# V of three batches, with a third of the fourth batch's context rows in the free columns of each stationary tile

## Chip, cores and metric

One core of a Trainium2 chip runs the kernel. The metric is device time in microseconds (us) of one execution, as the median of several runs.

## What is computed

The input x has 32 batches of 128 tokens by 128 features; each batch has a context of 77 rows by 256 features. Four blocks follow one another, each added to x through a tanh gate: cross attention with 16 heads of 64, a quantized feed-forward block with a depthwise convolution, a patch "depool" block, and a mixture of eight experts (top 2). The change touches the cross attention alone. Cut to what matters:

```python
kv = jnp.einsum('bmc,cf->bmf', context, Wkv)      # context: 32 x 77 x 256
k, v = jnp.split(kv, 2, axis=-1)                  # v: 32 x 77 x 1024
k, v = (_split_heads(k), _split_heads(v))         # 16 heads of 64
k = jnp.concatenate((nk, k), axis=-2)             # a null row joins the 77
v = jnp.concatenate((nv, v), axis=-2)
sim = jnp.einsum('bhid,bhjd->bhij', q * scale, k)
out = jnp.einsum('bhij,bhjd->bhid', jax.nn.softmax(sim, axis=-1), v)
```

## The kernel before

The main part is one stream of slots. A slot has a number s = 4b + q: batch b, quarter q of its heads (four heads). Groups g of four batches (GB = 4) run from -2 to 8, so that stages which work ahead or behind can share the same slots. Each engine has its own `slot` function, and the order of the calls in it is the order of that engine's instructions. Nothing but semaphores (the dictionary `m`) ties the engines together.

TensorE (PE) in slot s does, in this order: the scores of quarter q (L716), the transposes of the probabilities of slot s-2 (L724), in q = 1 the transpose for the expert gate (L730), in q = 2 the transpose of the quantized rows xq (L734), probabilities times V of slot s-3 (L743), **the V product of the next batch** (lines 748 to 756), in q = 1 the second feed-forward product (L760), in q = 3 the patch block's products (L767 to L777), the product G for one head of the next group (the key side, 128x308 wide), in q = 0 the transposes of q3 (L793), in q = 1 the context transposes of eight batches ahead (L810) and the gate product (L814), in q = 2 the transpose of h1 (L821), the convolution taps (three products of 512 columns, each split in three) and the transpose of h3 (L832), in q = 3 the output product (L840).

Every wide product is made by `split3` (L690): three fp32r products, low by high (L693), high by low (L694), high by high (L695; the records of the three carry names of both operands). The V product multiplies the 77 context rows of one batch (stationary, `ctxv_hi`/`ctxv_lo`, 2 x 128 rows by 77 columns) with 256 columns of Wv: two chunks of the contraction times three, so six matmuls for one quarter of one batch. Its result lies in the bank `VO`, columns 0 to 255; the other half, `AT`, takes the attention result. So there are 4 V products per batch, 16 per group, 128 in all.

ScalarE (ACT) copies each V result to `V` (L966), after the attention copy to `attnT` (L961) and before the copy `xsT` for the gate (L971, q = 1), the tanh (L975, q = 3), the copy of G (L981), and `q3T` (L986, q = 0). GpSimd (POOL) copies the context rows of one batch from `ctxT_hi`/`ctxT_lo` into `ctxv_hi`/`ctxv_lo` (L549, two casts in q = 1 of each batch), in front of an indirect DMA (L577) and the chain L557 to L562 for the third normalization in q = 2, whose result VectorE (DVE) needs for h3 (L1135). The quantized rows xq come from DVE's chain in q = 1: L1196 (after the product L760), L1127, L1132, L1213 to L1217.

`V` holds two batches, `ffn` four buffers of 512 columns (conv, tanh, act2, z3). After the last batches the experts follow (from L858 on).

Of the kernel before, what the change touches and what calls it, by code (L numbers as in the profile page):

```python
# [43 lines left out]
def build(nc, a, out):  # L44
# [21 lines left out]
    POWERS = 12  # L66
    CT_LAST = B


# [6 lines left out]
    with ctx:  # L76
# [11 lines left out]
        ctxT_lo = sb("ctxT_lo", [128, 2, CC, GB * J], F32R)  # L88
        ctxv_hi = sb("ctxv_hi", [128, 2, CC, J], F32R)
        ctxv_lo = sb("ctxv_lo", [128, 2, CC, J], F32R)  # L90
        tap_hi = sb("tap_hi", [128, 3, F], F32R)
# [38 lines left out]
        probsT = sb("probsT", [JN, 2, QH, S])  # L130
        V = sb("V", [JN, 2, H, DH])
        rden = sb("rden", [128, 2, QH])
# [55 lines left out]
        def part(n):  # L188
# [16 lines left out]
        eW2 = flat[:, E * (FF + FFC):E * (2 * FF + FFC)].rearrange("p (e c d) -> p e c d", e=E, c=FFC)  # L205
        wv = ffn[:, :, :].rearrange("p (c a) n -> p c (a n)", c=CC)
        eq = ffn[:, :, :].rearrange("p a n -> p (a n)")[:, 0:16 * J].bitcast(BF16).rearrange(
            "p (t j) -> p t j", t=32)
        at_most = ffn[0:1, :, :].rearrange("p a n -> p (a n)")[:, 0:TILES * E].rearrange("p (t e) -> p t e", e=E)
        at_most_n = ffn[0:1, :, :].rearrange("p a n -> p (a n)")[:, TILES * E:2 * TILES * E].rearrange("p (t e) -> p t e", e=E)  # L210
        tile_f = ffn[0:1, :, :].rearrange("p a n -> p (a n)")[:, 2 * TILES * E:2 * TILES * E + 6 * TILES].rearrange("p (i t) -> p i t", i=6)
        len_i = sb("len_i", [128, J], I32)
        len_f = sb("len_f", [128, J])
        len_sum = sb("len_sum", [128, J])
        len_wrap = sb("len_wrap", [128, J])
        token_no = sb("token_no", [128, 32])
# [22 lines left out]
        def results_at(of, i=0):  # L239
# [5 lines left out]
        ffn_flat = ffn[:, :, :].rearrange("p a n -> p (a n)")  # L245
        ctx_flat = ctxT_hi[:, :, :, :].bitcast(F32).rearrange("p a c j -> p (a c j)")
        w_out_flat = w_out[:, :, :].rearrange("p c d -> p (c d)")
        yg = [results_at(wv_flat), results_at(wv_flat, 1), results_at(attnT_flat), results_at(attnT_flat, 1),
              results_at(ffn_flat), results_at(ffn_flat, 1), results_at(ctx_flat), results_at(w_out_flat)]

# [85 lines left out]
        def upto(n, last):  # L336
            return min(n, last) if isinstance(n, int) else n

        def back(b, q, k, d):

            return b + (q - d) // 4, (q - d) % 4, (k + (q - d) // 4) % 4
# [15 lines left out]

        SMALL = 15
        LEN_LOADS = 4
# [3 lines left out]
        def _(sp):  # L363
# [14 lines left out]
            n = NULL_LOADS + 2  # L378
            for dst, src in (
# [91 lines left out]
        def _(pool):  # L471
# [22 lines left out]
            while k < POWERS:  # L494
# [21 lines left out]
            def slot(g, k, q, b, s):  # L516
                if isinstance(b, int) and b == B + 1 and q == 0:

                    pool.wait_ge(m["V_done"], 4 * B)
# [10 lines left out]
                if q == 1:  # L530
                    if valid(b - 2):
                        rstd(b - 2, var2, r2, m["rs2"], m["c_pool2"], mv2[:, 1:2], LN_EPS, m["st2"])
                    if b == 1:
                        pool.wait_ge(ld["x0"], 16)
                        pool.wait_ge(ld["x1"], 16)
                        pool.wait_ge(shift_ready, 1)
                    if valid(b - 1):
                        need(pool, m["x2_ready"], b - 1)
                        pool.tensor_tensor(xb[:, :], x_res[:, b - 1, :], ln_shift[:, :], ALU.add)\
                            .then_inc(m["xb_ready"], 1)  # L540
                    if valid(b + 2):

                        grp = g + (k + 2) // 4
                        kk = (k + 2) % 4
                        need(pool, m["cThi_ready"], b + 3)
                        need(pool, m["cTlo_ready"], b + 3)
                        need(pool, m["V_done"], 4 * (b + 1))
                        for to, of in ((ctxv_hi, ctxT_hi), (ctxv_lo, ctxT_lo)):
                            pool.tensor_copy(to[:, k % 2, :, :], of[:, grp % 2, :, kk * J:kk * J + J].bitcast(F32))\  # L549
                                .then_inc(m["cv_ready"], 1)  # L550
# [73 lines left out]
        def _(pe):  # L624
# [33 lines left out]
            pe.wait_ge(main_ready, 1)  # L658
            pe.wait_ge(prep_pool, 16 + POWERS + 6)

# [36 lines left out]
            def slot(g, k, q, b, s):  # L697
# [37 lines left out]
                if valid(s - 3, 4 * B):  # L735
                    t = s - 3
                    bt, qt, kt = back(b, q, k, 3)
                    need(pe, m["pT_ready"], t + 1)
                    need(pe, m["V_ready"], upto(s + 4, 4 * B))
                    need(pe, m["oT_ready"], t)  # L740
                    for i in range(QH):
                        half_of = DH * (i % 2)
                        mm = pe.matmul(AT[half_of:half_of + DH, S * (i // 2):S * (i // 2) + S], V[:, kt % 2, QH * qt + i, :],  # L743
                                       probsT[:, t % 2, i, :], start=True, stop=True)
                    mm.then_inc(m["oT_done"], 1)
                if s == -4:
                    pe.wait_ge(prep_split, 2)
                if valid(b + 1):
                    need(pe, m["cv_ready"], 2 * (b + 2))
                    need(pe, m["V_ready"], s + 4)  # L750
                    need(pe, m["oT_ready"], s - 3)
                    for c in range(CC):
                        mm = split3(VO[0:J, 0:QH * DH], ctxv_hi[:, (k + 1) % 2, c, :], ctxv_lo[:, (k + 1) % 2, c, :],
                                    wv_hi[:, c, QH * DH * q:QH * DH * (q + 1)], wv_lo[:, c, QH * DH * q:QH * DH * (q + 1)],
                                    c == 0, c == CC - 1)
# [133 lines left out]
        def _(act):  # L889
# [42 lines left out]
            def slot(g, k, q, b, s):  # L932
# [22 lines left out]
                if valid(s - 3, 4 * B):  # L955
                    t = s - 3
                    bt, qt, kt = back(b, q, k, 3)
                    need(act, m["oT_done"], t + 1)
                    need(act, m["V_done"], upto(s + 5, 4 * B))
# [3 lines left out]
                if valid(b + 1):  # L963
                    need(act, m["V_done"], s + 5)
                    need(act, m["oT_done"], s - 3)
                    act.activation(V[0:J, (k + 1) % 2, QH * q:QH * q + QH, :],  # L966
                                   VO[0:J, 0:QH * DH].rearrange("p (h d) -> p h d", h=QH), ACT.Copy).then_inc(m["V_ready"], 1)
                if q == 1 and valid(b - 4):
# [19 lines left out]
                if q == 1 and (not isinstance(b, int) or 0 <= b + 8 < CT_LAST):  # L988
                    need(act, m["cT_done"], b + 9)
                    need(act, m["G_done"], 16 * (g + 1))  # L990
                    need(act, m["cv_ready"], upto(2 * (b + 1), 2 * B))
                    act.activation(ctxT_hi[:, g % 2, :, k * J:k * J + J],
# [50 lines left out]
        def _(dve):  # L1043
# [93 lines left out]
            def slot(g, k, q, b, s):  # L1137
# [212 lines left out]
            dve.wait_ge(m["G_done"], 16 * NG)  # L1350
            dve.wait_ge(m["V_done"], 4 * B)
            no_of = tile_no[:, :].unsqueeze(2).broadcast_to([1, TILES, E])
# [85 lines left out]
```

## Time and profile before

| | us |
|---|---|
| median of 3 runs | 914.38 |
| lowest, highest | 913.20, 918.55 |
| the profiled execution's own time | 919.71 |
| its span from the first to the last instruction | 917.9 |

The page's rows give busy time and share of the span of each engine. A busy TensorE is not one at its peak: matmuls overlap, and the record of one lasts longer than the distance to the next. What a matmul costs is therefore read from the starts of those that follow one another. The granted TensorE clock is 1.00 (2.4 GHz) where nothing holds it back and 0.5 is 1.2 GHz. The idle time in brackets stands ahead of an instruction, with the instruction that released it.

### The profile page before, as it was taken

Reading aid. Unit: us, or ns where it says so; the run is one execution under the profiler, and the core shown is the slowest. Engines: PE = TensorE matmul, PEld = TensorE weight load, DVE = VectorE, ACT = ScalarE, POOL = GpSimd, SP = SyncE. Lnnn points to the kernel's source line nnn. Section 1 sums busy time; section 2 is a strip of 40 time slices with the busy share of each in tenths; the row PEclk is TensorE's granted clock in tenths of the full one; section 3 lists DMA queues with packets and bytes.
Section 4 is the critical chain, followed back from the end, with each engine's and each line's share of the span. In section 5 each row is a group of like instructions: output and inputs, shape, how many; then the busy total and the mean of one; then the engine's idle time right before and its main releaser. Section 6 shows DMA issues by size and latency. Waiting matters only on the chain.

```text
span 917.9 us, 23881 instructions
## 1 busy us (share of the span) xinstructions
PE 810.0 (88%) x6244; PEld 691.5 (75%) x6244; DVE 620.0 (68%) x2437; ACT 547.8 (60%) x2177; POOL 423.1 (46%) x848
## 2 busy tenths in 40 slices
PE   6899999999999999999999999998863289999970
PEld 6888887888888788888788888776642189999960
DVE  2845777777777777777777777776775535555537
ACT  4576676767677666667676767665531056666640
POOL 3012346544556554556654455564455234444440
PEclk9899999999999999999999999988875599999995
DMA  5410000000000000000000000000061112222218
GB/s 178 134 47 9 8 11 19 16 18 15 14 14 17 21 15 17 15 14 17 18 14 14 11 11 11 14 13 15 13 211 35 44 47 63 63 61 61 65 58 264
DMA packets 44416, 39.11 MB, mean 43 GB/s; under 512 B 10705, under 2 KB 38219, under 8 KB 44235
## 3 DMA queue, kind: packets, MB, share of 16 engines
q1 hardware_dynamic: 34296, 23.91, 9.2%
q0 software_dynamic: 4352, 8.95, 3.0%
q10 hardware_dynamic: 5664, 5.02, 1.7%
q8 instruction: 45, 0.74, 0.3%
q14 instruction: 59, 0.48, 0.2%
HBM read 25.74 MB, written 12.12 MB: 41 GB/s over the span
## 4 chain that ended last, share of the span: by engine, by line
PE 77%; DVE 12%; issue 4%; DMA 2%; POOL 2%; ACT 2%; SPq 0%; DVEq 0%; POOLq 0%; ACTq 0%
PE bank L693 11%; PE bank L694 9%; PE bank L695 9%; PE bank L866 8%; PE bank L743 8%; PE bank L876 7%; PE bank L716 6%; PE bank L840 5%; PE bank L724 5%; DVE x_res L1414 2%; DVE z L1216 1%; DVE raw_x L1127 1%; PE bank L734 1%; PE bank L767 1%; PE bank L858 1%
## 5 line engine op out<-in xcount | busy, mean ns | idle before, releaser
L952 ACT ACTIVATE probs<-bank,neg_top 128x78 f32<-128x78 f32 x512 | 157.9, 321 | 5.6 <-DVE neg_top L1153 4.8
L513 POOL TENSOR_SCALAR var_x<-mv_x 128x1 f32<-128x1 f32 x96 | 33.1, 345 | 272.4 <-DVE mv_x L1132 271.4
L938 ACT ACTIVATE probsT<-bank 78x512 f32<-78x512 f32 x128 | 76.1, 595 | 126.3 <-PE bank L724 126.2
L590 POOL DMA_INDIRECT ye_d<-ye,row_out x72 | 70.3, 976 | 97.1 <-DVE row_out L1395 92.2
L952 ACT ACTIVATION_READ_ACCUMULATOR probs<-bank,neg_top 128x1 f32 x512 | 103.4, 202 | 0.0
L1153 DVE TENSOR_REDUCE neg_top<-bank 128x4 f32<-128x312 f32 x128 | 59.6, 466 | 60.3 <-PE bank L716 59.8
L716 PE MATMUL bank<-G,hT 128*128 128x312 f32 x256 | 93.7, 448 | 0.5 <-ACT G L981 0.5
L743 PE MATMUL bank<-probsT,V 78*64 78x128 f32 x1024 | 85.6, 289 | 1.5 <-ACT V L966 1.1
L866 PE MATMUL bank<-xtT,w_now 128*128 128x128 f32 x576 | 82.5, 287 | 3.9 <-issue 2.2
L693 PE MATMUL bank<-ctxT_hi,A_lo 128*128 128x308 f32 x256 | 83.6, 327 | 1.3 <-DVE ctxT_lo L1220 1.3
L1023 ACT ACTIVATE hbT<-bank,w_now 128x128 f32<-128x128 f32 x288 | 81.8, 372 | 0.7 <-PE bank L866 0.5
L693 PE MATMUL bank<-wv_hi,ctxv_lo 128*77 128x256 f32 x256 | 80.1, 313 | 0.2 <-ACT V L966 0.2
L724 PEld LDWEIGHTS bank<-ident,probs 128*78 128x78 f32 x512 | 58.4, 119 | 29.0 <-DVE probs L1163 1.6
L866 PEld LDWEIGHTS bank<-xtT,w_now 128*128 128x128 f32 x576 | 71.2, 194 | 11.5 <-issue 6.1
L694 PE MATMUL bank<-ctxT_lo,A_hi 128*128 128x308 f32 x256 | 78.7, 308 | 0.0
L695 PE MATMUL bank<-ctxT_hi,A_hi 128*128 128x308 f32 x256 | 78.6, 307 | 0.0
L724 PE MATMUL bank<-ident,probs 128*78 128x128 f32 x512 | 77.9, 275 | 0.1
L577 POOL DMA_INDIRECT xe_d<-xs,row_now x64 | 70.8, 1107 | 14.7 <-issue 12.0
L876 PE MATMUL bank<-w_now,hbT 128*128 128x128 f32 x576 | 76.1, 275 | 0.1
L1376 DVE COPY w_now<-G 128x516 f32 x72 | 31.7, 441 | 64.4 <-PE bank L866 62.0
L695 PE MATMUL bank<-wv_hi,ctxv_hi 128*77 128x256 f32 x256 | 72.4, 283 | 0.0
L743 PEld LDWEIGHTS bank<-probsT,V 78*64 78x64 f32 x1024 | 54.3, 138 | 23.8 <-issue 20.6
(234 smaller groups left out, 2225.8 us busy)
## 6 DMA issues: line engine op xcount, KB each, us to landing
xt<-xe_d SPq DMA_DIRECT2D x72, 64.5 KB, 1.8
patch<-ctx SPq DMA_DIRECT2D x34, 77.0 KB
rows<-ctx SPq DMA_DIRECT2D x30, 77.0 KB
G<-L_ffn_W SPq DMA_DIRECT2D x1, 2048.0 KB, 8.5
out<-x_res SPq DMA_DIRECT2D x8, 256.0 KB, 3.3
ye_d<-ye,row_out POOLq DMA_INDIRECT x72
G<-L_xattn_Wkv SPq DMA_DIRECT2D x1, 1024.0 KB, 6.5
ffn<-L_xattn_Wkv SPq DMA_DIRECT2D x1, 1024.0 KB, 9.7
```

Source lines behind the costliest of these rows:

```text
L577: pool.indirect_dma_start(xe_d, bass.IndirectOffsetOnAxis(ap=row_now[:, o, q:q + 1], axis=0), xs[:, o, q, :], None).then_inc(m[f"scattered ...
L693: pe.matmul(o, w_lo, x_hi, start=first, stop=False)
L694: pe.matmul(o, w_hi, x_lo, start=False, stop=False)
L695: return pe.matmul(o, w_hi, x_hi, start=False, stop=last)
L716: pe.matmul(SC[s % 2][:, 0:QH * JN], hT[:, k % 2, :], G[:, g % 2, k, QH * q:QH * q + QH, :].rearrange("p h j -> p (h j)"), start=True, sto ...
L724: mm = pe.transpose(PT[0:JN, 128 * i:128 * i + 128], probs[:, t % 3, i, :], ident[:, :])
L743: mm = pe.matmul(AT[half_of:half_of + DH, S * (i // 2):S * (i // 2) + S], V[:, kt % 2, QH * qt + i, :], probsT[:, t % 2, i, :], start=True ...
L866: mm = pe.matmul(bank[2 + j % 2][:, 128 * c:128 * c + 128], w1_now[:, j % 4, 128 * c:128 * c + 128], xtT[:, j % 2, :], start=True, stop=True)
L876: mm = pe.matmul(bank[6 + j % 2][:, 0:D], hbT[:, (j + 2) % 4, c, :], w2_now[:, j % 2, c, :], start=(c == 0), stop=(c == FFC - 1))
L938: act.activation(probsT[:, t % 2, :, :].rearrange("p h s -> p (h s)"), PT[0:JN, :], ACT.Copy)\
L952: ins = act.activation(probs[:, s % 3, i, :], SC[s % 2][:, JN * i:JN * i + JN], ACT.Exp, bias=neg_top[:, s % 2, i:i + 1], accum_out=den[:, ...
L1023: ins = act.activation(hbT[:, (j + 3) % 4, c, :], bank[2 + (j + 1) % 2][:, 128 * c:128 * c + 128], ACT.Relu, bias=w1_now[:, (j + 3) % 4, F ...
```

## The change

The stationary side has 128 columns and a batch fills 77. The change puts a part of the fourth batch of a group into columns 96 to 127 of each of the other three: rows 0 to 31, 32 to 63, 64 to 76. So the V products run for three batches a group, 4 quarters each: twelve for sixteen, 96 in all. The slot q = 2 has none any more; q = 0, 1 and 3 have one each.

- PE: the six matmuls of a V product have 128 stationary columns for 77.
- ACT: each V product is copied out by two instructions: 77 partitions to the batch's `V`, and partitions 96 onwards (32, 32 or 13) to the fourth batch's.
- POOL: four casts for each of three batches (two of 154 elements per partition, two of 64 or 26) for two casts in each of four; two more memsets of 512 elements per partition at the start. The casts now wait for the contexts of the whole group.
- `V` holds four batches, so the null row is loaded by four small DMAs for two, on SP's queue, ahead of the other small loads.
- `ffn` shrinks to two buffers: act2 overwrites tanh, z3 overwrites conv, with a wait more for DVE's conv (on q_ready) and for ACT's tanh (on z_ready). Tables kept in `ffn` move to `attnT` and `V`; two expert result buffers move.

```diff
-        ctxv_hi = sb("ctxv_hi", [128, 2, CC, J], F32R)
+        ctxv_hi = sb("ctxv_hi", [128, 2, CC, 128], F32R)
-        V = sb("V", [JN, 2, H, DH])
+        V = sb("V", [JN, 4, H, DH])
-        ffn = sb("ffn", [128, 4, F])
-        conv, tanh_c, act2, z3 = (ffn[:, i, :] for i in range(4))
+        ffn = sb("ffn", [128, 2, F])
+        conv, tanh_c, act2, z3 = (ffn[:, i, :] for i in (0, 1, 1, 0))
...
+        def third_rows(c):
+            return min(32, J - 32 * c)
+        def v_jobs(s):
+            b, q = s // 4, s % 4
+            return min(max(3 * (b + 1) + (1, 2, 2, 3)[q], 0), V_JOBS)
+        def v_job(b, q):
+            n = 3 * (b + 1) + (0, 1, None, 2)[q]
+            return n, n // 12, n // 4 % 3, n % 4
...
+            for i in range(4):
                 sp.dma_start(V[J:JN, i, :, :], nk[1:2, :]...).then_inc(ld["small"], 16)
...
+            step(pool.memset(ctxv_hi[:, :, :, :].bitcast(F32), 0.0))
+            step(pool.memset(ctxv_lo[:, :, :, :].bitcast(F32), 0.0))
...
-                    if valid(b + 2):
+                    if valid(b + 2) and (k + 2) % 4 < 3:
...
+                        need(pool, m["cThi_ready"], 4 * grp + 4)
+                        need(pool, m["V_done"], 4 * (x - 1))
                         for to, of in ((ctxv_hi, ctxT_hi), (ctxv_lo, ctxT_lo)):
+                            pool.tensor_copy(to[:, x % 2, :, 0:J], of[..., c * J:c * J + J])
+                            pool.tensor_copy(to[:, x % 2, :, 96:96 + r], of[..., 3 * J + 32 * c:3 * J + 32 * c + r])
...
-                if valid(b + 1):
+                if valid(b + 1) and q != 2:
+                    n, gv, cv, qv = v_job(b, q)
+                    x = 3 * gv + cv
+                    need(pe, m["cv_ready"], 4 * (x + 1))
+                    need(pe, m["V_ready"], n)
                     for c in range(CC):
-                        mm = split3(VO[0:J, 0:QH * DH], ctxv_hi[:, (k + 1) % 2, c, :], ...
+                        mm = split3(VO[:, 0:QH * DH], ctxv_hi[:, x % 2, c, :], ...
...
+                    act.activation(V[0:J, x % 2, QH * qv:QH * qv + QH, :],
+                                   VO[0:J, 0:QH * DH]..., ACT.Copy)
+                    act.activation(V[32 * cv:32 * cv + r, 2 + gv % 2, QH * qv:QH * qv + QH, :],
+                                   VO[96:96 + r, 0:QH * DH]..., ACT.Copy).then_inc(m["V_ready"], 1)
...
+                    need(act, m["z_ready"], b - 2)
                     act.activation(tanh_c, conv, ACT.Tanh, scale=0.5)
...
+                    need(dve, m["q_ready"], b - 2)
                     dve.tensor_tensor(conv, T1[:, :], conv_b[:, :], ALU.add)
```

## Rows read from the trace of the kernel before

**Rows 1.** Busy time by stretch (us from the span's start), granted clock, DMA share, GB/s.
```profile
core 0: us, PE busy (x) PEld busy (x) DVE busy (x) ACT busy (x) POOL busy (x), PEclk, DMA share, GB/s
400.00:440.00 40.00, 39.05 (x311) 32.78 (x310) 30.68 (x128) 27.59 (x116) 22.51 (x47) 1.00 0.06 16
```
**Rows 2.** Timeline of PE, the scores that open slots: two with q = 0.
```profile
349.97 0.69 PE L716 MATMUL bank<-G,hT 128*128 128x312 f32 x2
...
369.79 0.69 PE L716 MATMUL bank<-G,hT 128*128 128x312 f32 x2
```
**Rows 3.** Timeline of PE, q = 0 to 2 of a steady batch (merged, x is the count).
```profile
411.38 0.34 PE L693 MATMUL bank<-wv_hi,ctxv_lo 128*77 128x256 f32 x1
411.56 0.28 PE L694 MATMUL bank<-wv_lo,ctxv_hi 128*77 128x256 f32 x1
...
412.15 0.30 PE L693 MATMUL bank<-ctxT_hi,A_lo 128*128 128x308 f32 x1
...
415.82 0.40 PE L760 MATMUL bank<-w2q,q3T 128*128 128x128 bf16 x4
...
417.09 0.35 PE L814 MATMUL bank<-w_gate,xsT 128*128 128x8 f32 x2
...
418.98 0.33 PE L734 MATMUL bank<-ident,xq 128*128 128x128 f32 x1 [0.47 <-DVE xq L1217]
```
**Rows 4.** Groups by shape: count | busy us, mean ns of one | idle before, releasers.
```profile
L840 PEld LDWEIGHTS bank<-w_out,attnT 128*128 128x128 f32 x512 | 60.4, 192 | 0.0
L695 PEld LDWEIGHTS bank<-wv_hi,ctxv_hi 128*77 128x77 f32 x256 | 37.6, 147 | 0.0
...
L1299 DVE SCALAR_TENSOR_TENSOR ffn<-ffn 128x512 f32<-128x512 f32 x32 | 22.1, 691 | 1.3 <-ACT ffn L975 0.9 <-issue 0.3
```
**Rows 5.** Timeline of all engines in q = 3: the output product's sixteen.
```profile
407.95 1.95 PE L840 MATMUL bank<-w_out,attnT 128*128 128x128 f32 x16
```
**Rows 6.** Timeline of ACT in the same q = 0 and q = 1.
```profile
410.90 0.59 ACT L938 ACTIVATE probsT<-bank 78x512 f32<-78x512 f32 x1 [2.32 <-PE bank L724]
...
413.38 0.39 ACT L966 ACTIVATE V<-bank 77x256 f32<-77x256 f32 x1
413.64 0.45 ACT L981 ACTIVATE G<-bank 128x308 f32<-128x308 f32 x1
...
416.72 0.28 ACT L971 ACTIVATE xsT<-bank 128x128 f32<-128x128 f32 x1
```
**Rows 7.** Timeline of POOL in the same q = 1.
```profile
416.99 0.31 POOL L549 CAST ctxv_lo<-ctxT_lo 128x154 fp32r<-128x154 f32 x1
417.47 1.11 POOL L577 DMA_INDIRECT xe_d<-xs,row_now  x1 [0.17 <-issue]
418.61 0.34 POOL L557 TENSOR_SCALAR var_x<-mv_x 128x1 f32<-128x1 f32 x1
```
**Rows 8.** Timeline of all engines, q = 2 and 3 of the batch before.
```profile
401.74 0.35 DVE L1135 TENSOR_SCALAR h<-x_res,mv_x,rstd_x 128x128 f32<-128x128 f32 x1 [1.15 <-POOL rstd_x L562]
...
403.84 0.27 PE L832 MATMUL bank<-ident,h 128*128 128x128 f32 x1
...
404.67 0.48 DVE L1153 TENSOR_REDUCE neg_top<-bank 128x4 f32<-128x312 f32 x1 [1.26 <-PE bank L716]
```
**Rows 9.** Timeline of PE in batch 28 (no G product any more), q = 1.
```profile
595.89 0.39 PE L814 MATMUL bank<-w_gate,xsT 128*128 128x8 f32 x2 [1.41 <-ACT xsT L971]
```
**Rows 10.** The same in batch 29, q = 1 and 2.
```profile
614.16 0.60 PE L814 MATMUL bank<-w_gate,xsT 128*128 128x8 f32 x2 [1.66 <-ACT xsT L971]
614.61 1.39 PE L716 MATMUL bank<-G,hT 128*128 128x312 f32 x2
...
620.86 0.39 PE L693 MATMUL bank<-tap_hi,xqT_lo 128*128 128x512 f32 x1
```
**Rows 11.** Timelines of SP's queue and of POOL in the opening stretch.
```profile
5.89 0.59 SPq L377 DMA_DIRECT2D V<-L_xattn_null_kv  x1
...
23.10 0.31 POOL L549 CAST ctxv_hi<-ctxT_hi 128x154 fp32r<-128x154 f32 x1 [12.63 <-ACT ctxT_hi L992]
```

More of the change, by code:

```diff
@@ L67, in build @@
     CT_LAST = B
+    V_JOBS = 12 * NG
+    assert 64 < J <= 77
     logp = np.float32(-0.001)
@@ L88, in build @@
         ctxT_lo = sb("ctxT_lo", [128, 2, CC, GB * J], F32R)
-        ctxv_hi = sb("ctxv_hi", [128, 2, CC, J], F32R)
-        ctxv_lo = sb("ctxv_lo", [128, 2, CC, J], F32R)
+        ctxv_hi = sb("ctxv_hi", [128, 2, CC, 128], F32R)
+        ctxv_lo = sb("ctxv_lo", [128, 2, CC, 128], F32R)
         tap_hi = sb("tap_hi", [128, 3, F], F32R)
@@ L205, in build @@
         eW2 = flat[:, E * (FF + FFC):E * (2 * FF + FFC)].rearrange("p (e c d) -> p e c d", e=E, c=FFC)
[L206 to L211, printed above, removed]
+        wv = attnT[:, :, :, :].rearrange("p a c s -> p a (c s)")
+        prep_flat = attnT[:, :, :, :].rearrange("p a c s -> p (a c s)")
+        eq = prep_flat[:, 0:16 * J].bitcast(BF16).rearrange("p (t j) -> p t j", t=32)
+        len_sum, len_wrap = (prep_flat[:, (16 + i) * J:(17 + i) * J] for i in range(2))
+        table = V[0:1, :, :, :].rearrange("p i h d -> p (i h d)")
+        at_most = table[:, 0:TILES * E].rearrange("p (t e) -> p t e", e=E)
+        at_most_n = table[:, TILES * E:2 * TILES * E].rearrange("p (t e) -> p t e", e=E)
+        tile_f = table[:, 2 * TILES * E:2 * TILES * E + 6 * TILES].rearrange("p (i t) -> p i t", i=6)
         len_i = sb("len_i", [128, J], I32)
         len_f = sb("len_f", [128, J])
-        len_sum = sb("len_sum", [128, J])
-        len_wrap = sb("len_wrap", [128, J])
         token_no = sb("token_no", [128, 32])
@@ L337, in upto, with v_of, attended @@
             return min(n, last) if isinstance(n, int) else n
+        def third_rows(c):
[6 more added lines that the diff above has]
+            return n, n // 12, n // 4 % 3, n % 4
+        def v_of(b, q):
+            g, k = b // 4, b % 4
+            return 12 * g + 4 * min(k, 2) + q + 1, ((3 * g + k) % 2 if k < 3 else 2 + g % 2)
+        def attended(b, q):
+            return 4 * b + q + 1 if b >= 0 else 0
         def back(b, q, k, d):
@@ L355, in build @@
         block = ctx.enter_context(nc.Block())
-        SMALL = 15
+        SMALL = 17
         LEN_LOADS = 4
@@ L376, in _ @@
                 sp.dma_start(nullk[64 * i:64 * i + 64, i:i + 1], nk[0:1, :].rearrange("o d -> d o")).then_inc(ld["nullk"], 16)
+            for i in range(4):
                 sp.dma_start(V[J:JN, i, :, :], nk[1:2, :].unsqueeze(1).broadcast_to([1, H, DH])).then_inc(ld["small"], 16)
-            n = NULL_LOADS + 2
+            n = 4 + 2
             for dst, src in (
@@ L517, in slot @@
                 if isinstance(b, int) and b == B + 1 and q == 0:
-                    pool.wait_ge(m["V_done"], 4 * B)
+                    pool.wait_ge(m["V_done"], V_JOBS)
                     pool.wait_ge(m["G_done"], 16 * NG)
@@ L540, in slot @@
                             .then_inc(m["xb_ready"], 1)
-                    if valid(b + 2):
[L543 to L547, printed above, removed]
+                    if valid(b + 2) and (k + 2) % 4 < 3:
+                        grp, c = (b + 2) // 4, (b + 2) % 4
+                        x = 3 * grp + c
+                        need(pool, m["cThi_ready"], 4 * grp + 4)
+                        need(pool, m["cTlo_ready"], 4 * grp + 4)
+                        need(pool, m["V_done"], 4 * (x - 1))
+                        r = third_rows(c)
                         for to, of in ((ctxv_hi, ctxT_hi), (ctxv_lo, ctxT_lo)):
-                            pool.tensor_copy(to[:, k % 2, :, :], of[:, grp % 2, :, kk * J:kk * J + J].bitcast(F32))\
+                            pool.tensor_copy(to[:, x % 2, :, 0:J], of[:, grp % 2, :, c * J:c * J + J].bitcast(F32))\
+                                .then_inc(m["cv_ready"], 1)
+                            pool.tensor_copy(to[:, x % 2, :, 96:96 + r], of[:, grp % 2, :, 3 * J + 32 * c:3 * J + 32 * c + r].bitcast(F32))\
                                 .then_inc(m["cv_ready"], 1)
@@ L658, in _ @@
             pe.wait_ge(main_ready, 1)
-            pe.wait_ge(prep_pool, 16 + POWERS + 6)
+            pe.wait_ge(prep_pool, 16 + POWERS + 8)
             def gain_jobs():
@@ L738, in slot @@
                     need(pe, m["pT_ready"], t + 1)
-                    need(pe, m["V_ready"], upto(s + 4, 4 * B))
+                    n, vb = v_of(bt, qt)
+                    need(pe, m["V_ready"], max(n, v_jobs(s - 1)))
                     need(pe, m["oT_ready"], t)
@@ L742, in slot @@
                         half_of = DH * (i % 2)
-                        mm = pe.matmul(AT[half_of:half_of + DH, S * (i // 2):S * (i // 2) + S], V[:, kt % 2, QH * qt + i, :],
+                        mm = pe.matmul(AT[half_of:half_of + DH, S * (i // 2):S * (i // 2) + S], V[:, vb, QH * qt + i, :],
                                        probsT[:, t % 2, i, :], start=True, stop=True)
@@ L747, in slot @@
                     pe.wait_ge(prep_split, 2)
-                if valid(b + 1):
-                    need(pe, m["cv_ready"], 2 * (b + 2))
-                    need(pe, m["V_ready"], s + 4)
+                if valid(b + 1) and q != 2:
[3 more added lines that the diff above has]
+                    need(pe, m["V_ready"], n)
                     need(pe, m["oT_ready"], s - 3)
                     for c in range(CC):
-                        mm = split3(VO[0:J, 0:QH * DH], ctxv_hi[:, (k + 1) % 2, c, :], ctxv_lo[:, (k + 1) % 2, c, :],
-                                    wv_hi[:, c, QH * DH * q:QH * DH * (q + 1)], wv_lo[:, c, QH * DH * q:QH * DH * (q + 1)],
+                        mm = split3(VO[:, 0:QH * DH], ctxv_hi[:, x % 2, c, :], ctxv_lo[:, x % 2, c, :],
+                                    wv_hi[:, c, QH * DH * qv:QH * DH * (qv + 1)], wv_lo[:, c, QH * DH * qv:QH * DH * (qv + 1)],
                                     c == 0, c == CC - 1)
@@ L958, in slot @@
                     need(act, m["oT_done"], t + 1)
-                    need(act, m["V_done"], upto(s + 5, 4 * B))
+                    need(act, m["V_done"], v_jobs(s))
                     need(act, m["y_done"], bt - 1)
@@ L962, in slot @@
                         .then_inc(m["oT_ready"], 1)
[L963 to L967, printed above, removed]
+                if valid(b + 1) and q != 2:
+                    n, gv, cv, qv = v_job(b, q)
+                    x, r = 3 * gv + cv, third_rows(cv)
+                    need(act, m["V_done"], n + 1)
+                    need(act, m["oT_done"], max(s - 3, attended(4 * ((x - 2) // 3) + (x - 2) % 3, qv), attended(4 * (gv - 2) + 3, qv)))
+                    act.activation(V[0:J, x % 2, QH * qv:QH * qv + QH, :],
+                                   VO[0:J, 0:QH * DH].rearrange("p (h d) -> p h d", h=QH), ACT.Copy)
+                    act.activation(V[32 * cv:32 * cv + r, 2 + gv % 2, QH * qv:QH * qv + QH, :],
+                                   VO[96:96 + r, 0:QH * DH].rearrange("p (h d) -> p h d", h=QH), ACT.Copy).then_inc(m["V_ready"], 1)
                 if q == 1 and valid(b - 4):
@@ L990, in slot @@
                     need(act, m["G_done"], 16 * (g + 1))
-                    need(act, m["cv_ready"], upto(2 * (b + 1), 2 * B))
+                    need(act, m["cv_ready"], 4 * (3 * g + min(k + 1, 3)) if b >= 0 else 0)
                     act.activation(ctxT_hi[:, g % 2, :, k * J:k * J + J],
@@ L1350, in _ @@
             dve.wait_ge(m["G_done"], 16 * NG)
-            dve.wait_ge(m["V_done"], 4 * B)
+            dve.wait_ge(m["oT_done"], 4 * B)
             no_of = tile_no[:, :].unsqueeze(2).broadcast_to([1, TILES, E])
```

3 lines of the change are left out of this document (2 added, 1 removed).

## Prediction

> **What bounds the kernel now.** I read first the busy time by stretch, to see where TensorE is full, then PE's timeline of a few batches for the period and for the waits, then the other engines' timelines beside the same slots, and last the batches behind the point where the G products end. Through the main part, as in the stretch shown, PE is busy for 39 of every 40 us at the full granted clock, DVE for 31, ACT for 28, POOL for 23 [rows 1]. A batch takes 369.79 - 349.97 = 19.82 us [rows 2]. In it PE waits in one place only: in q = 2, 0.47 us for the transpose of xq, which DVE finishes late [rows 3]. DVE in turn starts that chain only after PE's product L760 in q = 1. So the period is PE's own work from L734 in q = 2 over q = 3 and q = 0 to L760 in q = 1, and from there DVE's chain to xq, 415.82 to 418.98 [rows 3]. Work taken from PE between L760 and L734 would bring nothing; work taken anywhere else shortens the batch, as long as nobody else becomes late.
>
> **What the change takes away.** The V product of q = 2 stands behind L734 (its order: L734, L743, V), so it is on the path. The first of the six products starts at 411.38, the second at 411.56, and the next block at 412.15: 0.77 us, with 0.18 for the first and 0.12 for each of the other five [rows 3]. The 0.06 more of the first is paid by whatever comes behind L743, so it stays. I take 0.72 us per batch; the bounds are 0.71 and 0.77.
>
> **What it adds on PE.** The 576 matmuls that stay load 128 columns for 77. The load's record grows from 147 to 192 ns [rows 4], 45 ns. But it lies beside the matmul before it. The G block right behind has 128 columns and the same fp32r form, and the output product shows the tightest case: sixteen loads of 192 ns each [rows 4] with their matmuls in 1.95 us [rows 5]; the last record lasts about 0.28 of that, so the distance is (1.95 - 0.28) / 15 = 0.111 us, not more than the V products' 0.12. I take nothing, and keep 45 ns each (26 us in all) as the upper bound; nothing speaks for a gain.
>
> By the Trainium skill (TensorE: Matmul & The Clock Gate, "LDWEIGHTS" and "The mechanism") a load takes its number of columns over 1.2 in ns, and overlaps a running matmul only when the row groups differ; all rows are used here, so by it (107 - 64) ns times 576, an estimate of 24 us, would be lost. The trace does not agree: products with full row groups follow at 0.12 us though load and matmul records sum to over 0.4 [rows 3, 4].
>
> **ACT.** Each V product gets a second copy. Neighbouring copies start 0.26 us apart (413.38 to 413.64) though each lasts 0.39 [rows 6]; 32 partitions for 77 change nothing in the elements per partition, so I take 0.27, bounds 0.26 and 0.39. In q = 2 one copy goes. In q = 0 and q = 1 ACT works without a pause from 410.90 to xsT at 416.72 [rows 6], so both second copies push xsT back: 0.53 us, end 417.53 for 417.00. The gate product L814 stood at 417.09 [rows 3] and would now start near 417.6. From there the scores and four transposes take 418.98 - 0.47 - 417.09 = 1.42 us, so L734 could start at 419.0 - where it starts now, because of xq. The wait for xq only changes place. Price nothing; if a copy takes 0.39, 0.25 per batch. Queued behind the copy in q = 0 are G and q3T, which PE wants for L760 in q = 1; L743 of q = 1 wants the copy itself. V is ready at 413.77 now and then at 414.04 [rows 6], and L743 stands 1.3 us ahead of L760's 415.82 (eight matmuls and a V product between), at 414.5: hidden, and q3T with it, since L760 shows no wait. In q = 3 the tanh is 0.27 later; DVE waited for it 0.9 us in all 32 batches [rows 4], so it mostly comes early. Price nothing, bound 0.27 a batch if DVE's spare time in q = 1 did not take it up.
>
> **POOL.** In three of four batches two casts of 64 (or 26) elements stand more ahead of the indirect DMA and of the chain from L557 to h3; POOL is late there, since L557 follows L577 at once [rows 7]. A cast of 154 elements takes 0.31 [rows 7]; with 0.2 to 0.35 each for the small ones, h3 comes 0.4 to 0.7 us later. It ended at 402.09 and PE wants it for L832 at 403.84 less the 0.72 saved, 403.1 [rows 8]: 0.3 to 0.6 us of room. DVE then has 1.26 us idle ahead of the scores' maximum in q = 3 [rows 8]; 0.72 goes with PE's gain, up to 0.7 with POOL's delay: just enough. In the fourth batch POOL gets 0.7 us back. Price nothing, upper bound 0.2 per batch.
>
> **Buffers in ffn, V and attnT.** The two new waits ask for steps of the batch before that ended over 15 us earlier. Price nothing. The tile tables' wait on oT_done ends before the routing that stands ahead of it.
>
> **The ends.** Batches 3 to 27 are steady: 25 x 0.72 = 18.0 us. Batches -1 to 2 have less PE work per slot and ACT nearer to it: 2.0 for all (bounds 0 and 3). Batches 28 to 30 have V but no G products. There PE waits for ACT in q = 1: 1.41 us for xsT [rows 9], so the second copies lie on the path, 0.27 to 0.54 a batch, against 0.72. In batch 29 the wait of 1.66 is followed by scores that take 1.39 for 0.69: the clock is at its lower level, 1.2 GHz, until about 620.9 [rows 10], so half of 620.9 - 614.2, some 3 us, is lost there. A longer wait in batch 28 may bring that there too. I take 0 for the three, bounds 3.5 gained and 3 lost. At the start two more null-row DMAs of about 0.6 us each [rows 11] stand ahead of the small loads, which DVE's weight sums need; the two memsets fall into POOL's 12.63 us of idle time [rows 11]. I take 0.3 lost, bounds 0 and 1.3.
>
> **Sum.** 18.0 + 2.0 + 0 - 0.3 = 19.7 us. The profiled execution's own time is 919.71 (span 917.9), so it would be about 900.0; against the median 914.38 it is 894.7, and I forecast 894.5.
>
> **Rivals.**
> 1. ACT takes PE's place in q = 1. For: ACT has no pause there, and my sum leaves L734 no room at all. Against: 0.47 us of xq wait covers it. If a second copy costs 0.39 or the DVE chain also slips, each of 29 batches loses 0.15 to 0.5: 899 to 909. Chance 0.17.
> 2. The wider load sets the distance of the products. For: its record grows by 45 ns; against: [rows 5]. The gain is gone from 19.7 / 576 = 34 ns each. At 45 ns: 894.7 + 26 = 920.6. At a full 192 ns apart it is 0.075 x 576 = 43 us: 938. This one ends slower than before. It is also what the page named above gives: with its 24 us the time would be 919. Chance 0.06.
> 3. The granted clock falls in steady batches too, as it does in batch 29 behind a wait of 1.66 us [rows 10]. Against: the waits per batch stay near 0.5 us in the steady part. It would cost some 3 us in each batch that it hits; from seven batches on the gain is gone. With all 25: 970. Chance 0.03.
> 4. A removed V product also ends a wait that I do not see (V and G meet ACT's copies in turn), or the tail gains its bound: 887 to 890. Chance 0.06.
>
> My forecast (890 to 899) has 0.68.
>
> **How the numbers follow.** Low: 25 x 0.77 + 3 + 3.5 = 25.8, 888.6, and a little for rival 4: 887. High: the first rival nearly to its end, 905. What is left out is rivals 2 and 3 and the tip of the first, about 0.15. A measurement of this kernel can tell about 1% from no change, 9.1 us: faster means below 905.2. Faster: 0.68 + 0.06 + 0.13 = 0.87. Same: 0.04 of the first rival and 0.04 of the second: 0.08. Slower: 0.05 of the others.
>
> **What would show it.** The period from L716 to L716 of q = 0 is 19.1; PE's starts in V blocks stay at 0.12 us apart with loads of about 192 ns (rival 2: 0.16 or more); L814 waits some 0.5 us for xsT, and L734's wait for xq shrinks to about 0.1 (rival 1: it is gone, and L734 stands later behind L760 than 3.16 us); DVE's wait for L562 in q = 2 grows to 1.6; the clock is 1.00 to 580 us. The forecast is wrong if the distance from L760 to L734 grows, or if q = 2 gets a new wait, for h3 above all.

## Result and profile after

| | before | after |
|---|---|---|
| median, us | 916.25 (4 runs) | 905.28 (4 runs) |
| lowest, highest | 913.20, 918.55 | 903.71, 909.13 |
| the profiled execution's own time, its span | 919.71, 917.9 | 903.71, 901.9 |

The ratio of the two is 0.9889, with a 95% interval of 0.9839 to 0.9938: 11 us less. Faster, as forecast, but a change of 1.1% whose interval reaches down to 6 us, a little over half of the 19.7 us that the sum gave, and just above the forecast's range. The profiled executions lie 16 us apart. Part of that is scatter at both ends: in kernels whose opening is the same code, the third batch began anywhere between 70.9 and 73.4 us, and in kernels whose rest is the same, what follows from batch 31 on took 267 to 271 us. So what follows goes by the period of a steady batch, from one q = 0 slot to the next. It is given as the median over 20 periods; before it is 19.84 us. Where the periods alternate (before: 19.82, 19.84, 19.99, 19.84), the median leaves out part of what they add up to, so the mean over batches 4 to 27 stands beside it: before it is 19.87 us.

The page of the kernel after, busy time by engine:

```profile
PE 788.9 (87%) x6052; PEld 673.7 (75%) x6052; DVE 621.5 (69%) x2437; ACT 570.9 (63%) x2241; POOL 428.0 (47%) x882
```

Busy time in the stretch that answers to [rows 1]:

```profile
400.00:440.00 40.00, 38.54 (x303) 32.27 (x302) 31.14 (x129) 28.56 (x116) 23.05 (x54) 1.00 0.05 16
```

PE is less full than it was (38.5 for 39.1 of 40 us), ACT is fuller, the clock is the same. The scores that open q = 0, 1, 2, 3 and the next q = 0, in PE's timeline, beside [rows 2]:

```profile
361.30 0.69 PE L747 MATMUL bank<-G,hT 128*128 128x312 f32 x2
...
364.83 0.74 PE L747 MATMUL bank<-G,hT 128*128 128x312 f32 x2
...
369.87 0.77 PE L747 MATMUL bank<-G,hT 128*128 128x312 f32 x2
...
374.96 0.69 PE L747 MATMUL bank<-G,hT 128*128 128x312 f32 x2
...
380.80 0.69 PE L747 MATMUL bank<-G,hT 128*128 128x312 f32 x2
```

The period is 19.50 here, 19.52 in the median (0.32 less) and 19.53 in the mean (0.35 less), where 0.72 less was forecast. PE's timeline of q = 1 and the start of q = 2, beside [rows 3] (L794 is the second feed-forward product, L844 the context transposes, L848 the gate product, L765 the transpose of xq):

```profile
405.66 0.39 PE L724 MATMUL bank<-wv_hi,ctxv_lo 128*128 128x256 f32 x1
405.88 0.28 PE L725 MATMUL bank<-wv_lo,ctxv_hi 128*128 128x256 f32 x1
406.00 0.28 PE L726 MATMUL bank<-wv_hi,ctxv_hi 128*128 128x256 f32 x1
...
406.48 0.40 PE L794 MATMUL bank<-w2q,q3T 128*128 128x128 bf16 x4
...
407.62 0.30 PE L844 MATMUL bank<-ident,rows 77*128 77x77 f32 x2
408.65 0.39 PE L848 MATMUL bank<-w_gate,xsT 128*128 128x8 f32 x2 [0.73 <-ACT xsT L1009]
...
409.94 0.27 PE L765 MATMUL bank<-ident,xq 128*128 128x128 f32 x1
```

PE now stands idle for xsT, 0.73 us, and no longer for xq. ACT's timeline of the same q = 0 and q = 1, beside [rows 6] (L1002 is the first copy of a V product, L1004 the second):

```profile
403.70 0.38 ACT L995 ACTIVATE attnT<-bank 128x256 f32<-128x256 f32 x1
403.96 0.39 ACT L1002 ACTIVATE V<-bank 77x256 f32<-77x256 f32 x1
404.36 0.38 ACT L1004 ACTIVATE V<-bank 32x256 f32<-32x256 f32 x1
404.76 0.43 ACT L1020 ACTIVATE G<-bank 128x308 f32<-128x308 f32 x1
...
407.50 0.40 ACT L1002 ACTIVATE V<-bank 77x256 f32<-77x256 f32 x1
407.92 0.38 ACT L1004 ACTIVATE V<-bank 32x256 f32<-32x256 f32 x1
408.32 0.28 ACT L1009 ACTIVATE xsT<-bank 128x128 f32<-128x128 f32 x1
```

Read the starts. From attnT to the first copy 0.26 us, as before. But from the first copy to the second 0.40, and from the second to G 0.40: nothing overlaps on either side of the second copy. From the first copy to the next other instruction were 0.26 us [rows 6]; now 0.80. A second copy costs ACT 0.54 us, twice what was taken, and q = 0 and q = 1 hold two.

Where the 0.35 us comes from, in distances between starts on PE, means over 13 and 14 batches between 200 and 480 us:

| piece of the batch | before | after | difference |
|---|---|---|---|
| V block in q = 2 | 0.77 | none | -0.77 |
| G block behind the attention products in q = 2 | 0.85 | 0.95 | +0.10 |
| three V blocks that stay | 2.31 | 2.44 | +0.13 |
| context transposes to the gate product, q = 1 | 0.21 | 1.03 | +0.82 |
| the gate product | 0.21 | 0.24 | +0.03 |
| transposes of q = 2 to that of xq, and that itself | 1.30 | 0.64 | -0.66 |
| sum | | | -0.35 |

The fourth row is the new wait, the sixth the old one that vanished under it. Before: 0.47 us of idle time for xq. After: 0.73 for xsT. PE's own work, in the first three rows, fell by 0.54.

### The profile page after: what moved, and what is told of

Read it like the earlier page. It is cut to its first block, busy times and chain, and to the rows that moved or that the text cites. A ratio compares the mean times of both kernels' runs of the same rounds, so it can differ in the third digit from the quotient of the medians.

```text
span 901.9 us, 23558 instructions
## 1 busy us (share of the span) xinstructions
PE 788.9 (87%) x6052; PEld 673.7 (75%) x6052; DVE 621.5 (69%) x2437; ACT 570.9 (63%) x2241; POOL 428.0 (47%) x882
## 4 chain that ended last, share of the span: by engine, by line
PE 68%; DVE 9%; ACT 8%; issue 7%; POOL 4%; DMA 2%; SPq 0%; POOLq 0%; DVEq 0%; ACTq 0%
PE bank L724 9%; PE bank L900 8%; PE bank L910 7%; PE bank L775 7%; PE bank L725 7%; PE bank L726 7%; PE bank L747 6%; PE bank L755 5%; PE bank L874 4%; ACT probs L986 3%; DVE x_res L1454 2%; PE bank L848 1%; ACT V L1004 1%; ACT V L1002 1%; PE bank L892 1%
## 5 line engine op out<-in xcount | busy, mean ns | idle before, releaser
L542 POOL TENSOR_SCALAR var_x<-mv_x 128x1 f32<-128x1 f32 x96 | 35.4, 368 | 260.1 <-DVE mv_x L1171 259.2
L724 PE MATMUL bank<-ctxT_hi,A_lo 128*128 128x308 f32 x256 | 86.7, 339 | 1.2 <-DVE ctxT_lo L1260 1.2
L910 PEld LDWEIGHTS bank<-w_now,hbT 128*128 128x128 f32 x576 | 69.9, 192 | 0.3 <-issue 0.3
L1203 DVE TENSOR_TENSOR probs<-probs,rden 128x312 f32<-128x312 f32 x128 | 61.9, 484 | 4.4
```

Source lines behind the costliest of these rows:

```text
L724: pe.matmul(o, w_lo, x_hi, start=first, stop=False)
L910: mm = pe.matmul(bank[6 + j % 2][:, 0:D], hbT[:, (j + 2) % 4, c, :], w2_now[:, j % 2, c, :], start=(c == 0), stop=(c == FFC - 1))
```

## Experiments

Theory A: the second copies make ACT late, and PE meets that at xsT. Theory B: the missing gain lies in PE's own work with 128 columns. Beside each run stands its ratio to the kernel before, measured on the same chip, and its period, with the mean in brackets. The changed kernel: 0.9889 and 19.52 (19.53).

**1. xsT ahead of the copies.** In ACT's `slot`, the four lines of xsT move above the copy to attnT; nothing else.

```diff
+                if q == 1 and valid(b - 4):
+                    ...
+                    act.activation(xsT[:, :], T2[:, 0:S], ACT.Copy)
                 if valid(s - 3, 4 * B):
...
                     act.activation(attnT[...], AT, ACT.Copy)
```

> The changed kernel, with ACT's copy xsT (for the gate product) moved ahead of the copies attnT and V in q = 1. The changed kernel's batch takes 19.52 us and PE waits in it once, 0.73 us for xsT. Theory A (the second V copies make ACT late, and xsT is where it meets PE): the wait at the gate product goes, PE waits for xq instead by 0.2 to 0.3 us, the period falls by 0.4 to 0.5 to about 19.05 to 19.3, and the time by 5 to 12 us. Theory B (the loss lies in PE's own work with 128 columns): the period stays at 19.5, as the wait for xsT only covers another one.

Measured: 896.5 us, ratio 0.9784 [0.9742, 0.9825], period 19.31 (19.27). PE's waits from 120 to 540 us, of the changed kernel and then of this one:

```profile
PE bank L848 <- ACT xsT L1009: 15.6, 21, 0.9
```
```profile
PE bank L765 <- DVE xq L1257: 9.8, 21, 0.6
```

The wait for xsT is gone and the old one for xq is back, as it was before the change. ACT does the same work as in the changed kernel, so it is not its amount that counted but what stood ahead of xsT. A holds: the period is at the upper end of what it expected, the 9 us gained are inside it. B does not, as what holds the changed kernel up; PE's own 0.13 us for 128 columns are real, and show where this wait is gone.

**2. No second copy.**

```diff
                     act.activation(V[0:J, x % 2, ...], VO[0:J, 0:QH * DH]..., ACT.Copy).then_inc(m["V_ready"], 1)
-                    act.activation(V[32 * cv:32 * cv + r, 2 + gv % 2, ...], VO[96:96 + r, 0:QH * DH]..., ACT.Copy)
```

> The changed kernel without ACT's second copy of each V product (V of every fourth batch is left at zero, set once at the start: that part of the computation is left out). Theory A: ACT gets back 0.54 us per V product, the wait for xsT goes, PE waits 0.2 to 0.4 us for xq: period about 19.2 to 19.3, 6 to 9 us faster than the changed kernel. Theory B: at most 2 us faster.

Measured: 893.84 us, ratio 0.9747 [0.9708, 0.9786], period 19.18 (19.17), PE waits for xq alone. The second copies cost the changed kernel 0.34 us per batch (0.36 by the mean) and 11 us in all by the medians (13 by the ratios), as much as it had gained, and more than the 6 to 9 that A expected.

**3. The V product with 77 columns.**

```diff
-                        mm = split3(VO[:, 0:QH * DH], ctxv_hi[:, x % 2, c, :], ctxv_lo[:, x % 2, c, :],
+                        mm = split3(VO[0:J, 0:QH * DH], ctxv_hi[:, x % 2, c, 0:J], ctxv_lo[:, x % 2, c, 0:J],
```

> The changed kernel with 77 stationary columns in the V products for 128 (the columns of the fourth batch are left out, the copies run as before on what the bank holds). In the changed kernel the first product of a V block is followed after 0.22 us, before the change after 0.18; the others after 0.12 in both. Theory B: that 0.04 comes from the wider load, the V blocks shorten by 0.04 us each and the period by up to 0.12. Theory A: PE waits for xsT, so a shorter V block changes the wait (0.73 to 0.8 and more), not the period: the same time within 1 us.

Measured: 906.56 us, ratio 0.9882 [0.9842, 0.9923], period 19.49 (19.49). PE's timeline of one V block:

```profile
363.97 0.35 PE L724 MATMUL bank<-wv_hi,ctxv_lo 128*77 128x256 f32 x1
364.16 0.28 PE L725 MATMUL bank<-wv_lo,ctxv_hi 128*77 128x256 f32 x1
364.27 0.28 PE L726 MATMUL bank<-wv_hi,ctxv_hi 128*77 128x256 f32 x1
```

The first distance is 0.18 to 0.19 again, for 0.22 with 128 columns; a block has 0.77 us for 0.81. So the width costs PE 0.04 us per block, all of it at the first product, and the other distances stay at 0.12. The time does not move, and the period falls by 0.04, the block of q = 3 alone: for the blocks of q = 0 and q = 1 the distance to the gate product grew from 1.03 to 1.13 instead.

**4. The kernel before without the V slot of q = 2.**

```diff
-                if valid(b + 1):
+                if valid(b + 1) and q != 2:
```

This on PE and ACT, with the counts on V_done and V_ready taken down to three per batch.

> The kernel before, without the V product and its copy in q = 2, and nothing else changed (a quarter of V stays at zero, set once: that part of the computation is left out). It measures what the removed slot is worth by itself: 0.72 us per batch by the prediction's term, so 18 us over 25 steady batches and 20 to 23 in all (period 19.1); 0.55 per batch if the first product behind the attention products keeps more of its distance than was taken (period 19.25, 15 to 17 us).

Measured: 897.35 us, ratio 0.9772 [0.9723, 0.9821], period 19.17 (19.18): 0.67 per batch and 19.8 us in all, between the two outcomes named. That is the gain which the change had to offer, by itself, with nothing added. That it agrees in the total with the forecast's sum of 19.7 is partly luck: a batch gave less than 0.72, and batches 28 to 30, taken as nothing, took 55.9 us for 59.0. PE still waits for xq there:

```profile
367.06 0.33 PE L739 MATMUL bank<-ident,xq 128*128 128x128 f32 x1 [0.42 <-DVE xq L1222]
```

**5. What makes the second copy so dear.** Three kernels read or write it elsewhere. First, reading from the partitions 0, 32 and 96 for the three batches of a group:

```diff
-                                   VO[96:96 + r, 0:QH * DH]...
+                                   VO[(0, 32, 96)[cv]:(0, 32, 96)[cv] + r, 0:QH * DH]...
```

> The changed kernel with the second copy read from other partitions of the bank: for the first of three batches 32 partitions from 0 to partition 0, for the second 32 from 32 to partition 32, for the third 13 from 96 to partition 64 as in the changed kernel (V of every fourth batch is wrong thereby). In the changed kernel the second copy starts 0.40 us after the first and the next instruction 0.40 us after it, where neighbours otherwise follow at 0.26. If the new start partition on the reading side (96) breaks the overlap: 0.26 to 0.28 on both sides for the first batch, 0.40 for the third, and the second tells whether any start partition but 0 does. If it is the small number of partitions: 0.40 for all. In the time: 0 to 5 us faster than the changed kernel by the first, nothing by the second.

Measured: 904.37 us, ratio 0.9876 [0.9829, 0.9923], period 19.45 (19.42). ACT's timeline, first a copy 0 to 0, then one 32 to 32:

```profile
346.08 0.39 ACT L1002 ACTIVATE V<-bank 77x256 f32<-77x256 f32 x1
346.34 0.36 ACT L1004 ACTIVATE V<-bank 32x256 f32<-32x256 f32 x1
346.61 0.41 ACT L1020 ACTIVATE G<-bank 128x308 f32<-128x308 f32 x1
...
358.90 0.39 ACT L1002 ACTIVATE V<-bank 77x256 f32<-77x256 f32 x1
359.31 0.38 ACT L1004 ACTIVATE V<-bank 32x256 f32<-32x256 f32 x1
359.71 0.63 ACT L1014 ACTIVATE ffn<-ffn 128x512 f32<-128x512 f32 x1
```

The same 32 partitions and 256 columns: 0.26 us on both sides from 0, 0.40 from 32. It is not the small number of partitions. (One of the three batches overlaps now; the time is that of the changed kernel within the interval.) Second, all read from 0, written as before:

```diff
-                                   VO[96:96 + r, 0:QH * DH]...
+                                   VO[0:r, 0:QH * DH]...
```

> The changed kernel with the second copy read from partition 0 onwards for all three batches, and written to partitions 0, 32 and 64 as before (V of every fourth batch is wrong thereby). Reading from 0 and writing to 0 gave 0.26 us on both sides, reading from 32 and writing to 32 gave 0.40. If the reading side alone decides, all three follow at 0.26 to 0.28 now. If the writing side decides too, the second and the third batch stay at 0.40.

Measured, in a single run: 904.99 us, period 19.47 (19.41). First a copy to partition 0, then one to partition 32:

```profile
343.56 0.39 ACT L1002 ACTIVATE V<-bank 77x256 f32<-77x256 f32 x1
343.83 0.36 ACT L1004 ACTIVATE V<-bank 32x256 f32<-32x256 f32 x1
344.09 0.41 ACT L1020 ACTIVATE G<-bank 128x308 f32<-128x308 f32 x1
...
356.79 0.37 ACT L1004 ACTIVATE V<-bank 32x256 f32<-32x256 f32 x1
357.19 0.63 ACT L1014 ACTIVATE ffn<-ffn 128x512 f32<-128x512 f32 x1
```

A different start partition on the writing side alone breaks the overlap too. On the reading side alone it does as well: in the changed kernel the first of three batches is copied from 96 to 0, and stands 0.40 to 0.42 from both neighbours in q = 0 and q = 1 (the rows at 404.36 and 407.92 above). Third, the second copy in two halves, one behind the other:

```diff
+                    for hh in range(2):
+                        ins = act.activation(V[32 * cv:32 * cv + r, 2 + gv % 2, <2 heads>, :],
+                                             VO[96:96 + r, 2 * DH * hh:2 * DH * hh + 2 * DH]..., ACT.Copy)
```

> The changed kernel with the second copy in two instructions of 128 columns each, both reading from partition 96. If a change of the start partition from one instruction to the next is what keeps them from overlapping, the second half starts sooner after the first (0.13 to 0.17 us) than the first half's own record lasts (about 0.27). If any instruction that starts elsewhere than at 0 runs alone, it starts only when the first half has ended, after about 0.28 us.

Measured, in a single run: 911.46 us, period 19.65 (19.66). The record of one half, and the two merged:

```profile
L1005 ACT ACTIVATE V<-bank x192: 253/264/275, 40.1 to 640.4; 32x128 f32<-32x128 f32 x128, 13x128 f32<-13x128 f32 x64
```
```profile
406.55 0.39 ACT L1002 ACTIVATE V<-bank 77x256 f32<-77x256 f32 x1
406.95 0.44 ACT L1005 ACTIVATE V<-bank 32x128 f32<-32x128 f32 x2
407.41 0.43 ACT L1022 ACTIVATE G<-bank 128x308 f32<-128x308 f32 x1
```

Two halves of 0.26 us together last 0.44, so the second starts 0.18 after the first, while the first is still running. Two neighbours that both start at 96 and at the same target do overlap. What prevents it is the change of the start partition from one instruction to the next, and a lone instruction elsewhere has two such changes.

**6. The next bound.** If xsT and xq are the only two waits, moving both should leave PE alone. PE's second feed-forward product, from which DVE's chain to xq starts, moves ahead of the V product in q = 1:

```diff
+                if q == 1 and valid(b - 3):
+                    need(pe, m["qT_ready"], b - 2)
+                    ... (the four matmuls of w2)
                 if s == -4:
                     pe.wait_ge(prep_split, 2)
                 if valid(b + 1) and q != 2:
```

First in the changed kernel alone:

> The changed kernel with PE's second feed-forward product ahead of the V product in q = 1, and xsT where it was. This starts DVE's chain to xq 0.8 us earlier. In the kernel before the same move took 0.6 us off the period, since xq was its only wait. Theory A: here xsT is, so nothing is gained: period 19.4 to 19.5, time within 2 us of the changed kernel. If xq were still the hidden bound beneath it, the period would fall by 0.3 or more.

Measured: 903.61 us, ratio 0.9848 [0.9805, 0.9890], period 19.52 (19.53). Nothing gained in a steady batch: xq was not the wait there. Then in the kernel before:

> The kernel before with PE's second feed-forward product ahead of the V product in q = 1. Its only steady wait is 0.47 us for xq; with the chain started 0.8 us earlier it goes: period 19.35 to 19.4, 10 to 13 us faster. If q3T is not there yet, the product waits for it and less is gained.

Measured: 903.84 us, ratio 0.9839 [0.9782, 0.9896], period 19.22 (19.26), 0.62 less and 13 us in all, more than the 0.47 of idle time and than the 0.45 expected: here xq was. And xsT first in the kernel before, where it was not:

> The kernel before with ACT's copy xsT moved ahead of attnT and V in q = 1. In the steady batches PE waits for xq alone there, so the period stays at 19.8; in batches 28 to 30, where PE waited 1.4 to 1.7 us for xsT, it gains 1 to 3 us in all. A control for the same move in the changed kernel.

Measured: 913.79 us, ratio 0.9971 [0.9945, 0.9998], period 19.84 (19.87), unchanged; the three batches without G products took 55.4 us for 59.0, where 1 to 3 us less had been expected. Last, both moves in the changed kernel:

> The changed kernel with two moves: ACT's xsT ahead of attnT and V, and PE's second feed-forward product (which starts DVE's chain to xq) ahead of the V product in q = 1. Theory A: with the wait for xsT gone the wait for xq is the next, and starting its chain 0.8 us earlier takes that away too, unless q3T is late for the product: period 18.8 to 19.1, 10 to 18 us faster than the changed kernel. If ACT's work is the bound of q = 0 and q = 1 in more places than xsT, the period stays above 19.2.

Measured: **884.35 us, ratio 0.9628 [0.9568, 0.9689]**, period 18.89 (18.82). That beats both kernels, by a little more than expected. Its busy time:

```profile
400.00:440.00 40.00, 39.78 (x312) 32.81 (x312) 32.46 (x134) 31.20 (x125) 23.57 (x53) 1.00 0.07 20
```

PE is busy for 39.8 of 40 us. What the change brings here can't be read from these runs alone. The nearest is the kernel before with w2 first, 19.26 in the mean: 0.44 more. But that one has only one of the two moves, and it does wait for xsT, though its PE is recorded as busy for 40.00 of 40 us:

```profile
406.92 0.27 ACT L971 ACTIVATE xsT<-bank 128x128 f32<-128x128 f32 x1
406.96 0.30 PE L810 MATMUL bank<-ident,rows 77*128 77x77 f32 x2
407.23 0.39 PE L814 MATMUL bank<-w_gate,xsT 128*128 128x8 f32 x2
```

The gate product starts some 0.05 us after xsT has ended, in each of 14 batches between 200 and 480 us, and the record of the transposes ahead of it hides the gap. From the context transposes to the scores are 0.57 us there, for 0.32 with both moves in the changed kernel. An estimate from these figures: with xsT first too, the kernel before would have a period of 19.26 - 0.25 = 19.01, and the change would bring some 0.2 us per batch, not the 0.54 of PE's own work. That kernel was not run. The distances show where the rest goes, in small pieces: 0.07 at the attention products of q = 1, 0.1 at the taps and 0.08 right beside them, 0.12 around the transpose of xq. Who releases these was not tried.

## Why the forecast missed

- **What bounds the kernel** held: one wait per batch, for xq, and a removed slot behind it is worth nearly its whole length. Experiment 4 gave 19.8 us for it, and experiment 6 showed that xq is what bounds the steady batch before. But xsT stood right beneath it and had no room of its own: already before the change the gate product's weight load starts 0.05 us after xsT has ended, in each of 14 batches, and with the wait for xq gone the kernel waits for xsT.
- **The V block taken away**, 0.72 per batch: 0.67 (0.69 by the mean of experiment 4). The product that now follows the attention products pays 0.10 more (0.95 for 0.85), not 0.06.
- **The wider load on PE**, taken as nothing: 0.04 per block, 0.13 per batch. The bound of 45 ns for each product held; the others keep their 0.12 us. While PE waits for xsT only 0.04 of the 0.13 reaches the period (experiment 3). A line of the Trainium skill (TensorE: Matmul & The Clock Gate, "The mechanism") says that a load overlaps running matmuls only when the row groups differ. The trace disagrees, with 0.12 us between products of all rows whose loads alone take 189 ns. The same section also lets a load for the background weight buffer go ahead, which the trace would fit.
- **ACT: "I take 0.27, bounds 0.26 and 0.39" is the step that failed,** and with it "the wait for xq only changes place". The second copy costs 0.54 us. The working read the distance of two neighbours that start at the same partition and gave it to one that does not, and took the whole record, 0.39, for the upper bound. But an instruction that cannot overlap costs its own record plus the overlap that its neighbour loses. Two of them put xsT 1.02 us back (6.84 us behind the copy probsT that opens ACT's q = 0, at 401.48, for 5.82 in [rows 6]), where 0.53 was forecast. The forecast had put the gate product's delay at 0.5, about the whole 0.47 of the xq wait. It came 0.82 late, 0.85 with the 0.03 at the gate, and that is 0.19 beyond the 0.66 which the wait for xq and its transpose gave up.
- So what came was **rival 1**, given 0.17: its place (xsT), its signs (the wait for xq gone, the transpose of xq 3.46 us behind the second feed-forward product for 3.16) and its time (899 to 909) are what came. Its price for a second copy, 0.39, was too low as well. The sum left no room at this point, as the rival's text itself says; the chance did not reflect that.
- **POOL**: the small casts take 0.21 to 0.23, inside the 0.2 to 0.35, and no wait for h3 came. DVE's wait for POOL's chain did not grow to 1.6 but fell, 18.0 us in 23 batches (0.78 each) for the 1.15 of [rows 8]. Why was not tried.
- **Buffers, waits in ffn and V, the clock**: nothing, as taken. The clock is 1.00 in the steady part, up to 580 us; rival 3 did not come.
- **The opening**, 2.0 gained and 0.3 lost: batches 0 to 3 took 61.3 us for 62.8, 1.5 less with the 0.35 of batch 3. The loss of 0.3 is too small to be seen in the scatter.
- **Batches 28 to 30**, taken as nothing: 58.7 us for 59.0. The total is as taken by luck, its parts are not. PE waits 1.70 us for xsT in batch 28 where it waited 1.41 [rows 9], and 1.76 in the two behind it, and behind each of these waits the clock falls, in batch 28 too, as the prediction had feared. The granted clock, in the column ahead of the last two, is 0.50:

```profile
584.50:587.50 3.00, 3.00 (x15) 2.09 (x15) 1.85 (x6) 0.81 (x3) 2.54 (x6) 0.50 0.07 22
605.00:608.00 3.00, 3.00 (x17) 2.17 (x16) 2.13 (x10) 2.01 (x11) 1.83 (x5) 0.50 0.07 22
```

After the change it is at 1.2 GHz for 3.4 us in each of the three batches; before, for 6.8 us in batch 29 and 3.4 in batch 30. Both sum to 10.2 us. Batch 28 takes 19.07 us for 17.43, batch 29 19.80 for 21.30, batch 30 19.85 for 20.24.

Per batch, by the table: -0.67 from the removed block, +0.13 from the wider blocks, +0.19 from ACT, so -0.35, where -0.72 was forecast. These are distances, not what each would give back: the blocks give 0.04 (experiment 3), the copies 0.36 (experiment 2), more than ACT's 0.19, because without them xq came 0.16 us sooner than before the change. The records show where. One step of DVE's chain to xq, before the change and in experiment 2:

```profile
418.12 0.48 DVE L1216 TENSOR_SCALAR z<-h,qs 128x128 f32<-128x128 f32 x1
```
```profile
402.38 0.29 DVE L1255 TENSOR_SCALAR z<-h,qs 128x128 f32<-128x128 f32 x1
```

It lasts 0.48 us in each of 21 batches before, where it ends with POOL's indirect DMA instruction (418.58, [rows 7]), and 0.29 in 21 of 22 of experiment 2, where the two do not end together. Whether POOL holds it up was not tried.

## What to carry to other kernels

A wait that absorbs a delay is a budget; write down how much of it each added instruction spends, on both engines, and give a rival the chance that a budget of zero deserves. Price an added instruction on a pipelined engine by what it does to both neighbours, not by a distance read between others. When one wait goes and another appears, try the order of the instructions in the queue before the amount of work: moving one copy and one product, with no work taken away, brought twice what the change itself did, and moving the product alone in the kernel before took 0.62 us off the period, where the change took 0.35. And where periods alternate, add up means, not medians.

## What the runs showed of the hardware

- ScalarE copies of 256 columns from the bank follow at 0.26 us, though each is recorded with 0.38 to 0.40, as long as neighbours start at the same partitions. If the start partition changes on the reading side (96 for 0) or the writing side (32 for 0), they follow at 0.40 to 0.42: no overlap at all. Two halves with the same starts, recorded with 0.26, follow at 0.18. The Trainium skill (ScalarE: Activation LUTs, "What ACT_TABLE_LOAD costs") says that back-to-back ACTIVATEs overlap by about 93 ns; here it was 0.12 to 0.13 where the starts agree, and nothing where they do not.
- The side seems to count only against the neighbour's same side and memory: the copy from 96 to 0 was followed after 0.28 us by the tanh, which reads the other memory and also writes from partition 0; copies to 32 and 64 were followed by it after 0.40. This was seen three times between 200 and 480 us, not tried for itself.
- An fp32r matmul of 256 columns keeps its distance of 0.12 us whether 77 or 128 stationary columns are loaded; the first one behind the narrow attention products pays, 0.22 for 0.18.
- A PE recorded as busy for 40.00 of 40 us still waited some 0.25 us a batch (experiment 6): the starts show it, the busy time does not.
